# Deformable convolution sampled from x itself in transposed 32x32 strips, with the tap weights applied afterwards

## The chip, the cores and the metric

The kernel runs on all eight cores of one Trainium2 chip. Each core computes half of the output channels of one of four images; the cores do not exchange data. The metric is the device time of the slowest core in microseconds. A profile is one execution, taken on the slowest core.

## What is computed

The input x is 4 x 128 x 128 x 128 (image, channel, row, column) in float32. A first layer changes one 32x32 patch of each image (four small attention steps, each kept or not after a statistical test). The second layer, which the change concerns, is a bottleneck with a deformable 3x3 convolution:

```python
xd = relu(group_norm(w1 @ x))              # 32 channels, 128 x 128
off = conv3x3(xd, w_off)                   # 18 maps: (dy, dx) for each of 9 taps
for each pixel and tap k:                  # deform_conv
    py, px = y + ky + dy[k], x + kx + dx[k]
    sampled[k] = bilinear(xd, py, px)      # four corners, zero outside
o = einsum('bckhw,ock->bohw', sampled, w_def)   # sum over taps and channels
out = x + relu(group_norm(w3 @ (o + xd)))  # back to 128 channels
```

Where every offset is at most 1 in size, a tap's vertical position lies within three image rows, and both kernels have a fast path for that case. Another path, for larger offsets, is behind a flag (`phase3`) and is not entered with these inputs.

## The kernel before

`program` runs four phases one after the other, with a barrier between them. `phase1` loads x, runs the first layer and leaves xd before its normalisation in `xst` together with scale and shift `gn`. `phase2` is the main stage. `phase3` tests the flag. `phase4` normalises and stores.

`phase2` walks over 8 stripes (`CHUNKS`) of 16 image rows, and in a stripe over the rows one by one, in groups of four. Pixels of a row are the 128 partitions. The weights of the taps come first: for every row of xd, `fill_z` multiplies the row (stationary, in rounded pieces `xq`) by all 9 x 32 weight columns `wzq`, and ScalarE copies the result to `z` (`drain_z`, L993). The horizontal position is a "hat": `positions` (L1118) spreads the offsets of one tap to 128 source pixels x 512 target pixels, ScalarE takes the distance (L1030), and VectorE (L1214, six taps) or GpSimd (L950, three taps) makes min(distance, 1) - 1. Per image row TensorE then runs nine matmuls (L1165), one for each tap, with the 128x128 hat as the stationary operand and three rows of z (96 columns) as the moving one. A float32 matmul is two instruction records. VectorE multiplies the 27 x 32 results by the vertical weights `hy` (L1257, two instructions) and adds them up with one reduce (L1222). GpSimd adds xd to make `o2`; TensorE turns each group of four rows (L1081) and makes its Gram matrix (L1085), from which `phase4` works out the statistics of the last group norm without forming w3 @ o2. `fill_side` is what else shares the bank `ps_side`: the offset convolution (L1101) and the turning of the offsets (L1106).

The order on each engine is written out by hand: `row_events` and `side_uses` say between which taps of a row TensorE makes positions, z and side products, and the other engines have loops of the same form. `u_filled` and `u_drained` tie TensorE and VectorE together over two sets of banks, one image row each.

`phase4` computes the statistics, projects with `w3z` (L1524), scales on ScalarE (L1551), adds x on VectorE (L1583) and stores 16 times 256 KB.

In `phase1`, two forms of small tiles occur: L397 and L416 use 32 stationary columns and all 128 rows, one image in each column tile; L462 multiplies 32x32 by 32x32 for the four images, tile b of rows to tile b of columns, into four different PSUM banks (`lgs`). `load_shifted` and the copies at L265 prepare the first stripe. The first loads of GpSimd's queue are at L276.

## Time and profile before

| | us |
|---|---|
| median of three runs (705.05 to 709.49) | 707.34 |
| the profiled execution, slowest core | 704.41 |
| its span, first to last instruction, core 0 | 702.6 |
| spans of the eight cores | 688.1 to 702.6 |
| TensorE, VectorE, ScalarE, GpSimd busy | 589.2, 545.5, 343.7, 265.2 |
| mean granted TensorE clock, core 0 | 0.853 |

In the profile PE is TensorE's matmul side, PEld its weight loads, DVE VectorE, ACT ScalarE, POOL GpSimd and SP the queue that issues most transfers. L12 is line 12. A clock of 1.00 is 2.4 GHz and one of 0.50 is 1.2 GHz. Busy matmuls include their latency, so a busy PE need not be at its peak.

### The profile page before, as it was taken

The numbers are of one execution on the slowest core, as the hardware profiler recorded it, in microseconds if no ns is written. First come the engines' busy times: TensorE is split into PE (matmuls) and PEld (weight loads), VectorE is DVE, ScalarE is ACT, GpSimd is POOL, SyncE is SP. The second block draws the span as 40 slices with busy tenths as digits, with TensorE's granted clock in tenths as the row PEclk, the third lists the DMA queues.
The fourth block names the chain that finished last, engine by engine and source line by source line (L and its number), as shares of the span: only waits on it lengthen the run. The fifth ranks groups of instructions, "written<-read, shape, count | busy, mean of one in ns | idle before, by whom it ended". The sixth has DMA issues, their size and how long they took to land. (4 is left out here: it accounts for less than half of the span.)

```text
span 702.6 us, 13492 instructions; the slowest of 8 cores (688.1 to 702.6 us)
## 1 busy us (share of the span) xinstructions
PE 589.2 (84%) x5157; PEld 491.7 (70%) x5157; DVE 545.5 (78%) x920; ACT 343.7 (49%) x791; POOL 265.2 (38%) x190
## 2 busy tenths in 40 slices
PE   1778989647989799989989989989989999569555
PEld 0234434224779799988988989989989989569433
DVE  0344665467565969999999999999999999948924
ACT  0202312105654656766666658658567656324014
POOL 5100040001223654646556556646555544234000
PEclk9988768666766959989999989989989998858959
DMA  8969999700680600300419310121030000000037
GB/s 248 286 177 313 282 276 294 179 0 1 141 157 2 117 0 1 57 2 16 72 31 195 68 31 21 40 48 38 17 72 16 2 2 1 0 1 1 0 70 240
DMA packets 45300, 61.79 MB, mean 88 GB/s; under 512 B 5107, under 2 KB 34995, under 8 KB 44720
## 3 DMA queue, kind: packets, MB, share of 16 engines
q1 hardware_dynamic: 44576, 59.98, 34.0%
q8 instruction: 43, 0.70, 0.4%
q0 software_dynamic: 224, 0.54, 0.2%
q10 hardware_dynamic: 432, 0.37, 0.2%
q14 instruction: 25, 0.20, 0.1%
HBM read 53.27 MB, written 6.46 MB: 85 GB/s over the span
## 5 line engine op out<-in xcount | busy, mean ns | idle before, releaser
L1165 PEld LDWEIGHTS ps_u<-z,hats 128*128 128x128 f32 x2304 | 353.9, 211 | 15.4 <-issue 3.5
L1165 PE MATMUL ps_u<-z,hats 128*128 128x96 f32 x2304 | 349.3, 289 | 3.5 <-DVE prod L1257 3.5
L950 POOL TENSOR_SCALAR hats<-dist 128x512 f32<-128x512 f32 x93 | 184.6, 1985 | 135.4 <-ACT dist L1030 93.1
L1222 DVE TENSOR_REDUCE conv<-prod 128x32 f32<-128x864 f32 x128 | 210.0, 1641 | 0.0
L1030 ACT ACTIVATE dist<-ps_px 128x512 f32<-128x512 f32 x288 | 166.3, 595 | 61.8 <-PE ps_px L1118 56.2
L1257 DVE TENSOR_TENSOR prod<-ps_u,hy 128x480 f32<-128x480 f32 (+1 forms) x256 | 142.7, 598 | 10.7 <-PE ps_u L1165 9.6
L1118 PE MATMUL ps_px<-pxrows,sel 66*128 66x512 bf16 x288 | 120.7, 419 | 20.0 <-POOL hats L950 11.8
L1214 DVE TENSOR_SCALAR hats<-dist 128x512 f32<-128x512 f32 x195 | 91.4, 503 | 36.8 <-ACT dist L1030 36.3
L993 ACT ACTIVATE z<-ps_z 128x288 f32<-128x288 f32 x126 | 51.6, 410 | 39.1 <-PE ps_z L1078 38.5
L1118 PEld LDWEIGHTS ps_px<-pxrows,sel 66*128 66x128 bf16 x288 | 37.0, 129 | 29.6 <-issue 21.9
L1078 PE MATMUL ps_z<-wzq,xq 128*128 128x288 f32 x126 | 51.0, 405 | 1.9 <-ACT z L993 1.8
L397 PE MATMUL ps_y<-xr,w_in 128*32 128x480 f32 x256 | 44.0, 723 | 4.3 <-issue 2.5
L1101 PEld LDWEIGHTS ps_side<-woff,shifted 96*128 96x128 f32 x320 | 44.4, 204 | 0.0
L1101 PE MATMUL ps_side<-woff,shifted 96*128 96x150 f32 (+2 forms) x320 | 43.6, 295 | 0.0
L943 POOL TENSOR_TENSOR o<-conv,offs 128x128 f32<-128x128 f32 x32 | 19.6, 611 | 54.5 <-issue 36.3
L521 DVE BATCH_NORM_STATS2 y2stat<-ps_y 128x6 f32<-128x480 f32 x32 | 21.1, 658 | 23.3 <-PE ps_y L397 23.1
L312 POOL COPY shifted<-xres 32x2286 f32<-32x2286 f32 (+1 forms) x3 | 6.3, 2088 | 73.2 <-ACT xres L329 73.1
L416 PE MATMUL ps_k<-patch,proj 128*32 128x512 f32 x32 | 18.7, 717 | 15.6 <-DMA others<-in_patches 15.6
L999 ACT ACTIVATE gram<-ps_side 32x32 f32<-32x32 f32 x132 | 24.8, 188 | 13.8 <-PE ps_side L1085 12.0
L934 POOL TENSOR_TENSOR xq<-xs,xq 64x512 fp32r<-64x512 f32 x16 | 20.8, 1300 | 24.8 <-ACT xq L984 24.0
L329 ACT ACTIVATE xres<-ps_y 128x256 f32<-128x256 f32 x16 | 6.2, 384 | 48.6 <-PE ps_y L406 48.6
L934 POOL TENSOR_TENSOR xq<-xres,xq 64x512 fp32r<-64x512 f32 x12 | 15.5, 1288 | 37.6 <-ACT xq L984 37.3
(251 smaller groups left out, 568.4 us busy)
## 6 DMA issues: line engine op xcount, KB each, us to landing
xr<-in_x SPq DMA_DIRECT2D x16, 1920.0 KB, 12.6
shifted<-xd_padded SPq DMA_DIRECT2D x21, 320.0 KB, 5.6
xs<-xd_padded SPq DMA_DIRECT2D x64, 64.0 KB, 2.1
out<-y SPq DMA_DIRECT2D x16, 256.0 KB, 4.0
xres<-xd_padded SPq DMA_DIRECT2D x12, 256.0 KB, 7.5
xres<-in_xown SPq DMA_DIRECT2D x2, 1536.0 KB, 13.8
xd_padded<-xres SPq DMA_DIRECT2D x4, 520.0 KB, 7.3
others<-in_patches SPq DMA_DIRECT2D x1, 1536.0 KB, 13.8
```

What stands on the lines that cost most here:

```text
L397: mm = nc.tensor.matmul(ps_y2[IMG[b], h, 0:UNIT], wf, xr[:, j, b, h * UNIT:(h + 1) * UNIT], start=True, stop=True)
L934: in_turn(nc.gpsimd.tensor_tensor(xq[2 * IC:, t % 2, rows, :], piece_of(t, n)[2 * IC:], xq[2 * IC:, t % 2, rows, :], ALU.subtract), low_re ...
L950: in_turn(nc.gpsimd.tensor_scalar(hats[:, group % 2, k, :, :].rearrange("p r w -> p (r w)"), dist[:, (TAPS * group + k) % DISTS, :], 1.0, ...
L993: nc.scalar.activation(z[:, (t + 1) % 2, :, row, :], made, ACT.Copy).then_inc(z_drained, 1)
L1030: nc.scalar.activation(dist[:, q % DISTS, :], ps_px[:, q % 2, :], ACT.Abs).then_inc(px_drained, 1)
L1078: nc.tensor.matmul(z_bank(n)[:, 0:TAPS * IC], xq[:, (t + 1) % 2, row, :], wzq[:, :], start=True, stop=True).then_inc(z_filled, 1)
L1101: mm = nc.tensor.matmul(ps_side[:, OFFS * lo:OFFS * hi + OFFS], shifted[:, HALO - 1 + half * n + r, :], woff[:, lo - r + 2:hi - r + 3, :]. ...
L1118: nc.tensor.matmul(ps_px[:, q % 2, :], sel[:, k, :], pxrows[:, group // GROUPS % 2, GROUP * g:GROUP * g + GROUP, :].rearrange("p r w -> p ...
L1165: mm = nc.tensor.matmul(ps_u[:, i % 2, k // SPLITAT, n * K * IC:(n + 1) * K * IC], hats[:, g % 2, k, r, :], z[:, t % 2, k, i + ky:i + ky + ...
L1214: nc.vector.tensor_scalar(hats[:, group % 2, k, :, :].rearrange("p r w -> p (r w)"), dist[:, (TAPS * group + k) % DISTS, :], 1.0, -1.0, AL ...
L1222: nc.vector.tensor_reduce(conv[:, g % 2, r, :], prod[:, i % 2, :, :].rearrange("p m o -> p o m"), AX.X, ALU.add).then_inc(row_summed, 1)
L1257: done = nc.vector.tensor_tensor(prod[:, i % 2, lo:hi, :], ps_u[:, i % 2, bank, 0:(hi - lo) * IC].rearrange("p (m o) -> p m o", o=IC), ove ...
```

## The change

`phase2` samples xd first and applies the tap weights afterwards. A stripe of 16 rows is cut into four strips of 28 output columns, each read through a window of 32 columns (`WINDOW`, `STRIDE`), plus the 16 rightmost columns (`EDGE`), of which each of the four strips takes four rows. A strip's 32 partitions hold the 32 channels (`xw`, loaded by `load_strips`); VectorE's 32x32 block transpose (`turn`) puts the 32 columns of the window on the partitions (`xT`). The 512 output pixels of a strip lie along the free dimension: 16 x 28 and 4 x 16.

The offsets are convolved straight into that layout (L1001, L1006), cut into three bf16 parts on GpSimd (`cut`) and moved by DMA to where they can be multiplied (`place_cuts`). For each of the nine taps TensorE makes two products (`offsets`): horizontal distances `ps_d` and vertical offsets `ps_y`. ScalarE makes |distance| (`distance`) and two forms of the vertical offset (`fall`); VectorE makes the hat (`triangle`), GpSimd its negative (`positive`), and VectorE three products (`weigh`): hat times the weight of the row above, the own row and the row below. They are the `planes`.

`sample` runs twice for each of the three kernel rows of a stripe. Its stationary operand is one image row of one strip, 32 columns by 32 channels; the moving one is the planes of three horizontal taps and of up to three target rows, up to 3 x 3 x 28 columns. The three vertical contributions add up in PSUM. The four strips ("quads") use four tile rows; for half of the blocks (`TURN`) the tile column is shifted by one. The blocks of a pair are issued alternately. `keep` copies the sampled values to `vs`, and `add_taps` multiplies by the block-diagonal weights `wbd` and adds all nine taps up in `ps_sum`. `add_up` adds xd. `fill` with "h" multiplies by w3 in this stage already; h stays in `h_all`, its statistics come from bn_stats (`count`), and `phase4` has neither the Gram matrix nor the projection. x is loaded into `xres` during this stage. `phase1` loads other constants and the first strips.

The core of the diff (the steps of `fill` and `count`, the schedule tables and the removed code of rows, z and Gram matrices are left out):

```diff
+WINDOW = 32
+STRIDE = WINDOW - 4
+MAIN = ROWS * STRIDE
+EDGE = W - 4 * STRIDE
+EDGE_FROM = W - WINDOW + HALO
...
+XW_SETS = 3
+PLANE_SETS = 3
+BLOCKS = [("main", 0, 6), ("main", 6, 11), ("main", 11, 16), ("rest", 0, 4)]
+PAIRS = ((0, 1), (2, 3))
+TURN = (0, 1, 0, 1)
...
+                def load_strips(t):
+
+                    if t >= XW_SETS:
+                        sp.wait_ge(sums_ready, t - XW_SETS + 1)
+                    row = t * ROWS + PADROWS - HALO
+                    for q in range(4):
+                        line = slice(IC * q, IC * q + IC)
+                        for at, first_row, rows, col in ((0, row, ZROWS, STRIDE * q + 1 - HALO), (ZROWS * WINDOW, row + GROUP * q, EDGE_ROWS, EDGE_FROM + 1)):
+                            place = first_row * PW + col
+                            sp.dma_start(xw[line, t % XW_SETS, at:at + rows * WINDOW].rearrange("p (r j) -> p r j", j=WINDOW),
+                                         pattern(xdp[:, place:place + 1], (PW, rows), (1, WINDOW))).then_inc(xw_loaded[t % XW_SETS], 16)
...
+                def place_cuts(t):
+
+                    sp.wait_ge(cut_step, CUTS * (t + 1))
+                    if t >= 2:
+                        sp.wait_ge(y_filled, TAPS * (t - 1))
+                    for to, first in ((pxd, 0), (pyd, TAPS)):
+                        for q in range(4):
+                            line = WINDOW * q
+                            sp.dma_start(to[line:line + SPLIT * TAPS, t % 2, :],
+                                         cuts[line + first:line + first + TAPS, :, :].rearrange("p n w -> p (n w)")).then_inc(px_loaded, 16)
...
+                def positive(s):
+
...
+                    pool.wait_ge(hat_ready, s + 1)
+                    at_least(pool, planes_ready, s - 1)
+                    in_turn(nc.gpsimd.tensor_scalar(hatp[:, s % 2, :], hat[:, s % 2, :], -1.0, 1.0, ALU.mult, ALU.mult), hatp_ready, s + 1)
...
+                def cut(t, stage):
...
+                        in_turn(nc.gpsimd.tensor_copy(cuts[:, 0, :], x36[:, :]), cut_step, number_)
+                    elif stage == 1:
+                        in_turn(nc.gpsimd.tensor_tensor(left[:, :], x36[:, :], cuts[:, 0, :], ALU.subtract), cut_step, number_)
+                    elif stage == 2:
+                        in_turn(nc.gpsimd.tensor_copy(cuts[:, 1, :], left[:, :]), cut_step, number_)
+                    else:
+                        in_turn(nc.gpsimd.tensor_tensor(cuts[:, 2, :], left[:, :], cuts[:, 1, :], ALU.subtract), cut_step, number_)
...
-                def hat(group, k):
-                    last_done()
-                    pool.wait_ge(px_drained, TAPS * group + (k + 1))
-                    at_least(pool, u_filled, GROUP * group - GROUP)
-                    in_turn(nc.gpsimd.tensor_scalar(hats[:, group % 2, k, :, :].rearrange("p r w -> p (r w)"), dist[:, (TAPS * group + k) % DISTS, :],
-                                                    1.0, -1.0, ALU.min, ALU.add), *hats_made(group, k))
...
+                def distance(s):
+                    act.wait_ge(d_filled, s + 1)
+                    at_least(act, hat_ready, s - 1)
+                    nc.scalar.activation(away[:, s % 2, :], ps_d[:, :], ACT.Abs).then_inc(away_ready, 1)
+
+                def fall(s):
+                    act.wait_ge(y_filled, s + 1)
+                    at_least(act, planes_ready, s - 1)
+                    nc.scalar.activation(ydown[:, s % 2, :], ps_y[:, :], ACT.Copy)
+                    nc.scalar.activation(ady[:, s % 2, :], ps_y[:, :], ACT.Abs).then_inc(y_ready, 1)
+
+                def keep(n):
+                    act.wait_ge(v_filled, n + 1)
+                    at_least(act, taps_added, n - 1)
+                    for g in PAIRS[n % 2]:
+                        done = nc.scalar.activation(vs[:, V_AT[g]:V_AT[g + 1]], ps_v[:, g, 0:K * WIDTHS[g]], ACT.Copy)
...
+                def offsets(s):
+                    t, k = divmod(s, TAPS)
+                    pe.wait_ge(px_loaded, 16 * PLACED * (t + 1))
+                    at_least(pe, away_ready, s)
+                    nc.tensor.matmul(ps_d[:, :], sel2[:, 0, k, :], pxd[:, t % 2, :], start=True, stop=True).then_inc(d_filled, 1)
+                    at_least(pe, y_ready, s)
...
+                    t, ky = divmod(u, K)
+                    pe.wait_ge(v_kept, n + 1)
+                    if ky == 0 and pair == 0:
+                        at_least(pe, sums_ready, t)
+                    for g in PAIRS[pair]:
+                        for kx in range(K):
+                            mm = nc.tensor.matmul(ps_sum[:, SUM_AT[g]:SUM_AT[g + 1]], wbd[:, TURN[g], K * ky + kx, :],
+                                                  vs[:, V_AT[g] + kx * WIDTHS[g]:V_AT[g] + (kx + 1) * WIDTHS[g]],
+                                                  start=(ky == 0 and kx == 0 and g == 0), stop=False, skip_group_check=True)
...
+                def sample(n):
+                    u, pair = divmod(n, 2)
+                    t, ky = divmod(u, K)
+                    pe.wait_ge(planes_ready, K * (u + 1))
+                    pe.wait_ge(turned, t + 1)
+                    at_least(pe, v_kept, n - 1)
+                    steps = []
+                    for g in PAIRS[pair]:
+                        kind, i0, i1 = BLOCKS[g]
+                        steps.append([(g, r) for r in range(i0 + ky, i1 + ky + 2)])
+                    for g, r in (step for both in zip_longest(*steps) for step in both if step):
+                        kind, i0, i1 = BLOCKS[g]
+                        width, base, at = (STRIDE, 0, 0) if kind == "main" else (EDGE, MAIN, ZROWS * WINDOW)
+                        top = r - HALO - ky
+                        lo, hi = max(0, i0 - top), min(K - 1, i1 - 1 - top)
+                        out = ps_v[:, g, 0:K * WIDTHS[g]].rearrange("p (k w) -> p k w", k=K)[:, :, (top + lo - i0) * width:(top + hi + 1 - i0) * width]
+                        for q in range(4):
+                            part = slice(WINDOW * q, WINDOW * q + WINDOW)
+                            quad = (q + TURN[g]) % 4
+                            moving = pattern(planes[part, u % PLANE_SETS, 0, lo, base + (top + lo) * width:base + (top + lo) * width + 1],
+                                             (K * BANK, K), (BANK + width, hi - lo + 1), (1, width))
+                            mm = nc.tensor.matmul(out[IC * quad:IC * quad + IC], xT[part, t % 2, at + r * WINDOW:at + (r + 1) * WINDOW], moving,
+                                                  start=(r == i0 + ky), stop=False, skip_group_check=True)
+                    mm.then_inc(v_filled, 1)
...
+                def weigh(s, a):
+
+                    u, kx = divmod(s, K)
+                    target = planes[:, u % PLANE_SETS, kx, a, :]
+                    if a == 0:
+                        dve.wait_ge(hatp_ready, s + 1)
+                        nc.vector.scalar_tensor_tensor(target, ydown[:, s % 2, :], 0.0, hatp[:, s % 2, :], ALU.max, ALU.mult).then_inc(planes_ready, 1)
+                    elif a == 1:
+                        nc.vector.scalar_tensor_tensor(target, ady[:, s % 2, :], -1.0, hat[:, s % 2, :], ALU.add, ALU.mult)
...
+                    weigh(s, 2)
+                    weigh(s, 1)
+                    if s + 1 < SLOTS:
+                        triangle(s + 1)
+                    weigh(s, 0)
+                    if t < LAST and k == REACH_AT + CUT_LATER(t):
+                        reach(t + 1)
+                    if t < LAST and k == TURN_AT:
+                        turn(t + 1)
+                    if k == ADD_AT - TAPS and t:
+                        add_up(t - 1)
+                    if k == 0 and t >= 2:
+                        count(t - 2, 0)
```

TensorE in the middle of the main stage, before: one image row and the start of what follows it (ps_px are hat positions, ps_z the tap weighting of a later row, ps_side the turning of a finished group).

```order
L1118 MATMUL ps_px<-pxrows,sel 128x512
L1165 MATMUL ps_u<-z,hats 128x96 x3
L1118 MATMUL ps_px<-pxrows,sel 128x512
L1165 MATMUL ps_u<-z,hats 128x96 x3
L1118 MATMUL ps_px<-pxrows,sel 128x512
L1165 MATMUL ps_u<-z,hats 128x96 x2
L1078 MATMUL ps_z<-wzq,xq 128x288
L1165 MATMUL ps_u<-z,hats 128x96
L1081 MATMUL ps_side<-ident,o 128x128
```

After, on the same engine, a kernel row of an inner stripe: second tap's positions, first half of the sampling, next positions, weighting of the half before, and the start of the second half (x4 are the four strips, x8 two blocks of four).

```order
L1023 MATMUL ps_d<-pxd,sel 128x512
L1025 MATMUL ps_y<-pyd,sel 128x512
L1061 MATMUL ps_v<-planes,xT 32x3x28 x8
L1061 MATMUL ps_v<-planes,xT 32x3x56 x8
L1061 MATMUL ps_v<-planes,xT 32x3x84 x28
L1061 MATMUL ps_v<-planes,xT 32x3x56 x8
L1061 MATMUL ps_v<-planes,xT 32x3x28 x8
L1023 MATMUL ps_d<-pxd,sel 128x512
L1025 MATMUL ps_y<-pyd,sel 128x512
L1035 MATMUL ps_sum<-vs,wbd 128x140 x3
L1035 MATMUL ps_sum<-vs,wbd 128x64 x3
L1061 MATMUL ps_v<-planes,xT 32x3x28 x4
```

The nine stationary hats of a row are gone; 60 and 52 matmuls with 32x32 stationary tiles stand in their place, with the weighting of an earlier half between them.

VectorE in the middle of the main stage, before: one image row and the beginning of the next.

```order
L1214 TENSOR_SCALAR hats<-dist 128x512 x2
L1257 TENSOR_TENSOR prod<-ps_u,hy 128x480
L1257 TENSOR_TENSOR prod<-ps_u,hy 128x384
L1222 TENSOR_REDUCE conv<-prod 128x32
L1214 TENSOR_SCALAR hats<-dist 128x512 x2
```

After: one tap and what is placed behind it in an inner stripe (far is the largest offset, sums the result of the stripe before).

```order
L1107 SCALAR_TENSOR_TENSOR planes<-ydown,hat 128x512
L1101 SCALAR_TENSOR_TENSOR planes<-ady,hat 128x512
L1091 TENSOR_SCALAR hat<-away 128x512
L1099 SCALAR_TENSOR_TENSOR planes<-ydown,hatp 128x512
L1134 TENSOR_REDUCE far<-x 128x1
L1123 TENSOR_TENSOR sums<-ps_sum,xw 128x448
L1125 TENSOR_TENSOR sums<-ps_sum,xw 128x64
```

The multiplies no longer read TensorE's results: they make what TensorE streams, and stand ahead of it. The reduce per image row is gone.

## Rows read from the trace of the kernel before

**Rows 1.** By stretch: from:to, length, busy us (instructions) per engine, clock, DMA share, GB/s.
```profile
165.00:183.00 18.00, 15.04 (x61) 9.31 (x62) 15.74 (x27) 12.34 (x23) 3.41 (x1) 0.69 0.22 46
183.00:265.50 82.50, 74.98 (x455) 70.76 (x455) 53.83 (x88) 46.12 (x107) 34.23 (x22) 0.73 0.43 79
265.50:660.50 395.00, 363.46 (x2785) 347.36 (x2783) 376.89 (x560) 239.42 (x573) 206.11 (x131) 0.92 0.17 33
660.50:674.60 14.10, 1.76 (x8) 1.01 (x6) 6.24 (x7) 1.88 (x10) 0.43 (x1) 0.69 0.01 3
674.60:702.60 28.00, 18.48 (x136) 11.60 (x136) 12.91 (x25) 9.84 (x9) 0.00 (x0) 0.80 0.69 193
```

**Rows 2.** Page, costliest groups: shapes, count; busy us, mean ns; idle before, releaser.
```profile
L950 POOL TENSOR_SCALAR hats<-dist 128x512 f32<-128x512 f32 x93 | 184.6, 1985 | 135.4 <-ACT dist L1030 93.1
L1222 DVE TENSOR_REDUCE conv<-prod 128x32 f32<-128x864 f32 x128 | 210.0, 1641 | 0.0
L1030 ACT ACTIVATE dist<-ps_px 128x512 f32<-128x512 f32 x288 | 166.3, 595 | 61.8 <-PE ps_px L1118 56.2
L1257 DVE TENSOR_TENSOR prod<-ps_u,hy 128x480 f32<-128x480 f32 (+1 forms) x256 | 142.7, 598 | 10.7 <-PE ps_u L1165 9.6
...
L1214 DVE TENSOR_SCALAR hats<-dist 128x512 f32<-128x512 f32 x195 | 91.4, 503 | 36.8 <-ACT dist L1030 36.3
```

**Rows 3.** Timeline of TensorE, one image row: start us, us, instruction, count.
```profile
400.03 0.38 PE L1118 MATMUL ps_px<-pxrows,sel 66*128 66x512 bf16 x1
400.25 0.58 PE L1165 MATMUL ps_u<-z,hats 128*128 128x96 f32 x4
...
401.13 1.92 PE L1165 MATMUL ps_u<-z,hats 128*128 128x96 f32 x16
```

**Rows 4.** Timeline of TensorE in the first stage, tiles of 32 columns.
```profile
60.13 1.20 PE L397 MATMUL ps_y<-xr,w_in 128*32 128x480 f32 x8
...
125.30 0.24 PE L462 MATMUL ps_q<-qT,kT 32*32 32x32 f32 x4
125.48 0.70 PE L397 MATMUL ps_y<-xr,w_in 128*32 128x480 f32 x4
```

**Rows 5.** Line 462, 29.0 to 30.3 us: ns min/median/max, first and last start.
```profile
L462 PE MATMUL ps_k<-qT,kT x64: 191/191/212, 29.1 to 30.2; 32*32 32x32 f32 x64
```

**Rows 6.** By stretch, as rows 1: stretches of one clock each.
```profile
72.00:95.00 23.00, 21.76 (x326) 9.95 (x318) 14.39 (x31) 6.20 (x12) 1.84 (x1) 0.81 0.93 293
201.60:222.00 20.40, 19.30 (x87) 18.11 (x86) 8.71 (x13) 9.45 (x22) 6.05 (x5) 0.50 0.34 55
363.00:413.00 50.00, 46.56 (x385) 44.43 (x384) 49.83 (x75) 33.56 (x81) 29.38 (x18) 1.00 0.53 106
413.20:420.00 6.80, 6.80 (x33) 6.61 (x32) 6.80 (x11) 3.02 (x8) 3.74 (x3) 0.50 0.00 0
683.00:694.50 11.50, 11.50 (x108) 7.30 (x104) 7.68 (x7) 7.58 (x7) 0.00 (x0) 1.00 0.73 205
```

**Rows 7.** Timeline of GpSimd and VectorE where both work at once.
```profile
339.34 1.37 POOL L934 TENSOR_TENSOR xq<-xs,xq 64x512 fp32r<-64x512 f32 x1
...
339.16 1.83 DVE L1214 TENSOR_SCALAR hats<-dist 128x512 f32<-128x512 f32 x2
...
351.85 1.92 POOL L950 TENSOR_SCALAR hats<-dist 128x512 f32<-128x512 f32 x1
...
351.97 0.70 DVE L1200 SCALAR_TENSOR_TENSOR hy<-hy 128x144 f32<-128x144 f32 x1
```

**Rows 8.** Groups of VectorE by shape, the whole span.
```profile
L562 DVE STREAM_TRANSPOSE qT<-qs 128x512 f32<-128x512 f32 x8 | 5.5, 696 | 1.1 <-ACT qs L343 0.9
...
L1230 DVE TENSOR_TENSOR xq<-dist,xq 64x512 fp32r<-64x512 f32 x3 | 2.1, 690 | 0.1
```

**Rows 9.** Page, DMA issues: count, KB each, us to landing.
```profile
others<-in_patches SPq DMA_DIRECT2D x1, 1536.0 KB, 13.8
```

**Rows 10.** Timeline of the SP queue, the output.
```profile
684.71 14.63 SPq L1515 DMA_DIRECT2D out<-y  x16
```

935 lines of the change are left out of this document (361 added, 574 removed).

## The prediction

> **What bounds the kernel now.** I read the stretches by stage first. The main stage, in which the eight stripes of 16 image rows are sampled, takes 82.5 us for the first stripe and 395 us for the other seven, 56.4 us each, of a span of 702.6 us [rows 1]. In those seven VectorE is busy 376.9 of 395 us and TensorE 363.5: the two take turns at every image row. Then the costliest groups [rows 2]: per image row VectorE has one reduce of 864 values (1.64 us), two multiplies out of PSUM (598 ns each on average) and 1.5 hat pieces (503 ns), about 3.6 us with the small work, or 58 us in 16 rows: it sets the pace. TensorE's timeline shows why it is nearly as full: a float32 matmul is two passes, and 16 passes of only 96 columns take 1.92 us, so 109 ns each once the 0.28 us of the last is taken off [rows 3]; the load of 128 float32 stationary columns lasts longer than the 80 ns that 96 columns stream (by the price below). The clock was 1.00 from 363 to 413 us and 0.50 from 413.2 to 420 us [rows 6]; the page's clock line shows one such dip in each stripe. Behind the main stage stand 14.1 us of last groups and barrier and 28.0 us of normalisation and output [rows 1].
>
> **Prices from before.** With 256 columns and two tiles of 64 stationary columns side by side, 108 passes took 11.5 us at clock 1.00 [rows 6]: 213 ns a pass and tile, so 0.83 ns a column and pass, 1.66 ns a column of a float32 matmul. Tiles do run side by side: eight passes of 480 columns onto four column tiles took 1.20 us [rows 4], where one tile alone would need 8 x 0.40 us even at full clock. Four 32x32 tiles on the diagonal do too: 64 passes per name, 128 in all, in 29.1 to 30.2 us, 8.6 ns each, the rows of ps_q being like those of ps_k [rows 5].
>
> **The change, on TensorE, per stripe at clock 1.00.** Sampling: per kernel row, two halves. In a half two blocks run on different tiles (TURN), four quads each, so eight tiles. The longer block of the first half streams 3 x 28 x 3 x 6 = 1512 columns per tile, 2.52 us; that of the second 1260 columns, 2.10 us. Three kernel rows give 13.9 us, with 6% for the ends of short matmuls 14.7. Weighting: 24 passes a kernel row, six each of 168, 140, 140 and 64 columns: 140, 117, 117 and (the load) 109 ns, 2.9 us, times three 8.7. Positions: 18 bf16 matmuls; one started 0.22 us ahead of the next instruction [rows 3], so 3.9 us. Offset convolution: three times 512 columns on four column tiles side by side, 2.6 us. The projection h: 16 matmuls of 112 and 4 of 64 columns on one tile at a time, 3.4 us. Some 14 changes between tile shapes at 0.17 us, the gap from the last 32x32 pass (125.30) to the next 128x32 (125.48) [rows 4]: 2.4 us. Together **35.7 us**. This goes away: the 2304 passes of L1165, z, turn, gram.
>
> **VectorE and GpSimd per stripe.** Nine taps, each three scalar_tensor_tensor on 128x512 from SBUF and one tensor_scalar. The nearest row is a tensor_tensor of 512 columns, 690 ns [rows 8]; back to back less, since the 256 multiplies of L1257 are busy 142.7 us and not 256 x 598 ns [rows 2], 41 ns less each or about 80 for the one of a pair that is followed at once: I take 0.61, and 0.33 for the tensor_scalar: 2.16 us a tap. GpSimd negates each hat, 1.99 us [rows 2] while VectorE works. They disturb each other: two tensor_scalar on VectorE took 1.83 us, the second not ending before GpSimd's tensor_tensor of 1.37 us was over, and a scalar_tensor_tensor of 144 columns took 0.70 us beside a GpSimd tensor_scalar, but ended 1.1 us before it [rows 7]. So a GpSimd tensor_scalar holds VectorE up only in part; from that row about 0.42 us at its start, and I assume as much at its end: 0.85 a tap. Nine taps: 27.1 us. The cuts of the offsets on GpSimd hold it up 3.6 us (two tensor_tensor in full, two copies in part); transpose of 896 columns (696 ns for 512 [rows 8], so 1.2), the sums 0.8, statistics 1.3 and reach 0.6 are 3.9. Together **34.6 us**. ScalarE: 27 pieces of 595 ns [rows 2], copies of v about 6 us, three drains 1.8: 24 us, hidden.
> By the Trainium skill ("SBUF — State Buffer", section "SBUF: two separate sides") the port pair of the two is "an exclusive lock, not a bandwidth split", held for the whole instruction. For the tensor_tensor the trace agrees; for the tensor_scalar the 0.70 us row does not.
>
> **Pace.** TensorE's 35.7 us is just the longer, both nearly full. I add 2 us of waiting: the positions of the next stripe need its convolution, four GpSimd cuts and eight DMAs, which come about when TensorE gets there (behind that wait stand its weighting and sampling, and ScalarE and VectorE wait for its positions). And I keep one dip to half clock per stripe, 6.8 us long as now, 3.4 us lost. **41.1 us** a stripe, 328.8 for eight, and 6 us for the first kernel rows at half clock.
>
> **The rest.** Head: GpSimd's first loads grow from 0.4 to 2.6 MB by their shapes (now sel, fixed, w36, wbd) beside the patches, which now land after 13.8 us [rows 9] and hold up the first matmul; at the stage's some 240 GB/s at most 9.4 us, at least 0, I take 5. Preparation of the main stage, now 18 us [rows 1]: convolution 6, drain and cuts to 10.7, eight DMAs to about 17, then first tap 4.4 and two more taps 6: 27.4 us, 9.2 more. Strips for stripe 0 are loaded inside the first stage. Tail: after the last sampling 6.5 us (weighting, sum, projection, statistics), barrier 4.7, statistics chain 5.5, first part 1.3, then the 4 MB of output, which bound the end before (14.63 us of issues and their landing, 17.5 us [rows 10]); 35.5 us against 42.1 now. The 16.3 us of projection matmuls there lay beside that output, so their going is worth little.
> Sum: 164.9 + 5 + 27.4 + 328.8 + 6 + 35.5 = 567.6 us of span, 1.8 around it: 569.4 in place of the profiled execution's 704.4. The median of the runs is 2.9 us (0.4%) above that execution; I say 571.
>
> **Rivals.**
> A, VectorE and GpSimd in turn, the lock in full or GpSimd starved between back-to-back VectorE work: 2.16 + 1.92 = 4.1 us a tap, 44 us a stripe, 47 with waits: 571 + 8 x 5.9 = 618. For it: the 1.83 us row; against: the 0.70 us row [rows 7]. This is what the skill's rule above would give.
> B, blocks that share a row of tiles run one after the other: 4.62 + 3.06 = 7.7 us a kernel row for 4.9: 8.3 more a stripe, 638. Against: four moving streams through all 128 rows side by side [rows 4].
> C, clock at 0.81 as in the dense stretch from 72 to 95 us [rows 6]: 35.7 becomes 43.9, 637. For it: float32 weighting is as dense as that; against: 363 to 413 us ran at 1.00.
> D, slower: the four quads of a block write one PSUM bank from four different rows of tiles and exclude each other. The diagonal passes of before went to four different banks (lgs), so nothing in the trace excludes it. Then a half takes four times as long, 55.4 us of sampling for 14.7, and the total is 571 + 326 = 897. It decides from about 17 us more a stripe, if sampling takes over 31.7 us, less than 3.7 of eight tiles' work at a time.
> The Trainium skill ("TensorEngine Tiling (Array Packing)", section "Restrictions and Gotchas") says that different row tiles cannot access the same PSUM bank simultaneously; taken to the letter that is D, 897 us. No run here shows it yet.
> E, slower too: the clock does not come up. From 201.6 to 222 us it stayed at 0.50 though TensorE was busy 19.3 of 20.4 us [rows 6], and 32x32 tiles use half of the array. TensorE then needs 71.4 us a stripe: 571 + 8 x 30.3 = 813.
> F, better: no dip, no wait, 36 us a stripe: 530.
>
> **Chances.** Forecast (540 to 600) 0.46, A 0.15, B 0.06, C 0.09, F 0.12, D 0.06, E 0.04, 0.02 for anything near no change. About 1% is what a measurement of this kernel tells from no change; faster by more than that is forecast, A, B, C and F: 0.88, within 1% 0.02, slower 0.10. Range 500 to 700: it takes in F with no head cost, C and B together, A with a poor head; D and E stay out.
>
> **What would show it.** Per stripe 38 to 44 us between the first sampling matmuls; a half of sampling at 2.5 us and eight matmul records started within one of their durations (D: 10 us a half; B: 4.6); scalar_tensor_tensor at 0.65 to 0.7 us with some at 1.1 (A: most at 1.1 or more, VectorE full and TensorE idle before its samples for planes); clock 1.00 with a dip a stripe (C, E by the clock itself); 27 us from the second stage's start to the first sample. TensorE busy under 70% of the main stage, or a pace set by DMA waits for px_loaded over 4 us a stripe, would make the reasoning wrong even with a time in the range.

## The result and the profile after

The changed kernel takes 583.58 us (median of 4 runs, 583.02 to 584.14), the kernel before 706.19 (4 runs) on the same chip: a ratio of 0.826, 95% interval 0.821 to 0.830. The profiled execution took 583.71 us with a span of 581.9, on core 6. The forecast was 571 in a range of 500 to 700, with a span of 567.6. In some runs the cores of one die show a lower granted clock and take longer; the medians in this document are of all runs, the ratios and intervals leave such runs out, and experiments 2 and 8, with one and two of four runs left, have no ratio.

First the stretches by stage, as in [rows 1]: from:to, length, busy us per engine, clock, DMA share, GB/s. The first convolution matmul starts at 167.3 us, the first sampling matmul at 197.8, the last ends at 538.8.

```profile
0.00:167.30 167.30, 114.65 (x1720) 51.45 (x1721) 79.89 (x212) 34.91 (x72) 18.20 (x27) 0.80 0.73 226
167.30:197.80 30.50, 10.76 (x63) 2.97 (x64) 14.22 (x22) 10.19 (x19) 6.90 (x8) 0.52 0.70 136
197.80:538.80 341.00, 278.03 (x6628) 227.13 (x6677) 206.45 (x317) 152.07 (x315) 104.27 (x97) 0.88 0.22 45
223.50:483.30 259.80, 211.71 (x5038) 175.15 (x5080) 165.42 (x250) 120.91 (x251) 86.61 (x78) 0.89 0.27 54
538.80:553.30 14.50, 6.52 (x65) 6.14 (x64) 2.15 (x5) 1.94 (x4) 0.00 (x0) 0.93 0.01 3
553.30:581.90 28.60, 0.58 (x2) 0.50 (x2) 13.92 (x31) 11.61 (x17) 0.00 (x0) 0.50 0.64 148
```

The fourth line is six stripes, from one arrival of positions to the seventh: 43.3 us each, where the kernel before needed 56.4. In them TensorE is busy 35.3 us a stripe, VectorE 27.6 (from 53.8), ScalarE 20.2. No engine is full.

The page's costliest groups, which answer to [rows 2]:

```profile
L1061 PE MATMUL ps_v<-planes,xT 32*32 32x252 f32 (+5 forms) x5376 | 128.4, 312 | 0.0
L893 POOL TENSOR_SCALAR hatp<-hat 128x512 f32<-128x512 f32 x72 | 74.9, 1040 | 230.8 <-DVE hat L1091 212.5
...
L1025 PE MATMUL ps_y<-pyd,sel 128*128 128x512 bf16 x72 | 30.9, 429 | 82.4 <-DMA pyd<-cuts 65.0
L1035 PE MATMUL ps_sum<-vs,wbd 128*128 128x140 f32 (+2 forms) x576 | 87.0, 307 | 0.0
L1107 DVE SCALAR_TENSOR_TENSOR planes<-ydown,hat 128x512 f32<-128x512 f32 x72 | 64.8, 901 | 0.8 <-ACT ady L947 0.6
...
L1099 DVE SCALAR_TENSOR_TENSOR planes<-ydown,hatp 128x512 f32<-128x512 f32 x72 | 49.2, 683 | 11.5 <-POOL hatp L893 11.5
```

The line to stop at is the third: TensorE stood 65.0 us before a position matmul, for the transfers that place the offset cuts (pyd). One of the eight waits is that of the preparation (15.1 us); the other seven are the boundaries of the stripes, 49.9 us. TensorE's timeline at one of them shows the wait and what the clock does behind it:

```profile
254.92 2.76 PE L1061 MATMUL ps_v<-planes,xT 32*32 32x84 f32 x120
267.29 0.63 PE L1025 MATMUL ps_y<-pyd,sel 128*128 128x512 bf16 x1 [9.61 <-DMA pyd<-cuts]
267.72 2.78 PE L1035 MATMUL ps_sum<-vs,wbd 128*128 128x140 f32 x12
...
280.47 1.49 PE L1035 MATMUL ps_sum<-vs,wbd 128*128 128x140 f32 x12
281.89 2.34 PE L1061 MATMUL ps_v<-planes,xT 32*32 32x84 f32 x104
...
311.05 0.63 PE L1025 MATMUL ps_y<-pyd,sel 128*128 128x512 bf16 x1 [7.63 <-DMA pyd<-cuts]
```

The same twelve weighting matmuls take 2.78 us right behind the wait and 1.49 later: the half-clock dip of a stripe is still there, but it now begins in the wait. By stretch: the wait, what stands behind it, and the rest of the stripe (columns as above):

```profile
257.68:267.29 9.61, 0.01 (x1) 0.13 (x2) 1.16 (x2) 0.00 (x0) 0.00 (x0) 0.68 0.56 133
267.29:271.00 3.71, 3.71 (x16) 3.49 (x16) 2.64 (x4) 2.47 (x5) 0.93 (x1) 0.50 1.18 238
271.00:303.42 32.42, 31.47 (x829) 25.45 (x833) 23.85 (x37) 17.78 (x37) 13.84 (x12) 0.99 0.15 26
```

So a stripe is 36.1 us of work, some 1.8 of it lost at clock 0.50, and at the first six boundaries 7 to 10 us of standing. Why the positions are late is seen on GpSimd, VectorE and SyncE's queue:

```profile
296.26 0.21 DVE L1125 TENSOR_TENSOR sums<-ps_sum,xw 128x64 f32<-128x64 f32 x1
296.45 1.63 POOL L908 TENSOR_TENSOR cuts<-left,cuts 128x512 bf16<-128x512 f32 x1
296.49 3.98 SPq L835 DMA_DIRECT2D xw<-xd_padded  x8
300.52 1.96 SPq L866 DMA_DIRECT2D xres<-in_xown  x2
302.58 3.34 SPq L846 DMA_DIRECT2D pxd<-cuts  x4
305.96 3.20 SPq L846 DMA_DIRECT2D pyd<-cuts  x4
```

The cuts are done at 298.1 us. SyncE stood at the strips (xw), which wait for the sums of an earlier stripe (ready at 296.5), and then issued those eight transfers and two of the residual ahead of the cuts: 4.5 us. The eight issues of the cuts take another 6.6, landing 1.9; TensorE goes on at 311.05. No strips stand ahead at the first boundary, where the wait was 7.50 us, and at the last, where it was only 3.18 us.

One more wait of TensorE lies inside the last stripe: 6.13 us up to 508.29 us, for the vertical offsets of a tap (ady), with the sampling half behind it at 5.14 us in place of 2.76. Experiment 6 shows where it comes from.

In the tail the output goes out in 32 transfers, where [rows 10] had 16 in 14.63 us:

```profile
559.32 20.45 SPq L1397 DMA_DIRECT2D out<-h_all  x32
```

### The profile page after: what moved, and what is told of

It is laid out like the page before. It is cut to its first block and busy times, and to the rows that moved or that the text cites. A ratio compares the mean times of both kernels' runs of the same rounds, so it can differ in the third digit from the quotient of the medians.

```text
span 581.9 us, 19085 instructions; the slowest of 8 cores (572.3 to 581.9 us)
## 1 busy us (share of the span) xinstructions
PE 410.5 (71%) x8469; PEld 288.2 (50%) x8520; DVE 316.6 (54%) x584; ACT 210.7 (36%) x426; POOL 129.4 (22%) x132
## 5 line engine op out<-in xcount | busy, mean ns | idle before, releaser
L1061 PE MATMUL ps_v<-planes,xT 32*32 32x252 f32 (+5 forms) x5376 | 128.4, 312 | 0.0
L893 POOL TENSOR_SCALAR hatp<-hat 128x512 f32<-128x512 f32 x72 | 74.9, 1040 | 230.8 <-DVE hat L1091 212.5
L1061 PEld LDWEIGHTS ps_v<-planes,xT 32*32 32x32 f32 x5376 | 99.4, 107 | 30.9 <-issue 9.3
L941 ACT ACTIVATE away<-ps_d 128x512 f32<-128x512 f32 x72 | 43.3, 602 | 143.0 <-remote 142.8
L1035 PEld LDWEIGHTS ps_sum<-vs,wbd 128*128 128x128 f32 x576 | 87.6, 212 | 8.3 <-issue 2.1
L1035 PE MATMUL ps_sum<-vs,wbd 128*128 128x140 f32 (+2 forms) x576 | 87.0, 307 | 0.0
L1107 DVE SCALAR_TENSOR_TENSOR planes<-ydown,hat 128x512 f32<-128x512 f32 x72 | 64.8, 901 | 0.8 <-ACT ady L947 0.6
L1101 DVE SCALAR_TENSOR_TENSOR planes<-ady,hat 128x512 f32<-128x512 f32 x72 | 57.6, 800 | 0.0
L1099 DVE SCALAR_TENSOR_TENSOR planes<-ydown,hatp 128x512 f32<-128x512 f32 x72 | 49.2, 683 | 11.5 <-POOL hatp L893 11.5
L953 ACT ACTIVATE vs<-ps_v 128x504 f32<-128x504 f32 (+1 forms) x96 | 42.8, 513 | 9.4 <-PE ps_v L1061 9.4
L947 ACT ACTIVATE ady<-ps_y 128x512 f32<-128x512 f32 x72 | 44.0, 611 | 0.0
L1014 PE MATMUL ps_side<-sums,w3r 128*64 128x112 f32 x256 | 30.5, 296 | 1.6 <-DVE sums L1125 0.9
L424 PE MATMUL ps_k<-patch,proj 128*32 128x512 f32 x32 | 18.7, 715 | 18.1 <-DMA others<-in_patches 18.1
L1001 PE MATMUL ps_side<-shifted,w 96*32 96x448 f32 x192 | 23.5, 584 | 3.1 <-ACT shifted L961 3.1
## 6 DMA issues: line engine op xcount, KB each, us to landing
others<-in_patches SPq DMA_DIRECT2D x1, 1536.0 KB, 16.3
```

What stands on the lines that cost most here:

```text
L893: in_turn(nc.gpsimd.tensor_scalar(hatp[:, s % 2, :], hat[:, s % 2, :], -1.0, 1.0, ALU.mult, ALU.mult), hatp_ready, s + 1)
L941: nc.scalar.activation(away[:, s % 2, :], ps_d[:, :], ACT.Abs).then_inc(away_ready, 1)
L947: nc.scalar.activation(ady[:, s % 2, :], ps_y[:, :], ACT.Abs).then_inc(y_ready, 1)
L953: done = nc.scalar.activation(vs[:, V_AT[g]:V_AT[g + 1]], ps_v[:, g, 0:K * WIDTHS[g]], ACT.Copy)
L1014: nc.tensor.matmul(target[:, :, STRIDE * q:STRIDE * q + STRIDE], w3[:, q, :], sums[:, GROUP * b * STRIDE:GROUP * (b + 1) * STRIDE], start= ...
L1035: mm = nc.tensor.matmul(ps_sum[:, SUM_AT[g]:SUM_AT[g + 1]], wbd[:, TURN[g], K * ky + kx, :], vs[:, V_AT[g] + kx * WIDTHS[g]:V_AT[g] + (kx ...
```

## The experiments

Theory: TensorE's own work paces a stripe, and what comes on top is the late positions, late through the order of SyncE's queue and the place of the convolution. Rivals: only one of the two; the dip that comes back once the wait is gone; and for the sizes, rivals A, B and D of the prediction. Medians are of 4 runs or more; the kernel before beside them ran at 705 to 709 us (709.01 beside experiments 1 to 4, 706.19 beside the changed kernel, so a difference between these two sets is uncertain by 2 to 3 us). Kernel 3 is the kernel of experiment 3, and so on; each profile is of the slowest core of its run, and that is not always the same core.

**1. SyncE's order.**

```
                     load_shifted(t + 2)
-                if t + 3 <= LAST:
-                    load_strips(t + 3)
+                if 3 <= t + 2 <= LAST:
+                    load_strips(t + 2)
```

> SyncE issues the strips of stripe t+2 (and the residual's loads) after the offset cuts of the next stripe, not before them. Theory (the positions arrive late because SyncE's queue stands at strips that wait for the sums of the stripe: cuts were done at 298.1 us, but their first transfer was issued at 302.6): the wait of TensorE for the positions falls by about 4.5 us in each of six stripes, from 7.5 to 3, and the time from 583.6 to about 557 to 560. Rival 1 (the convolution comes too late, the queue is not what counts): within 1% of 583.6. Rival 2 (the half-clock dip, which now lies in the wait, comes back beside the work): half of the gain, about 572.

Measured: 561.47 us, ratio 0.790 (0.786 to 0.794). The waits of TensorE (us in total, times, longest), and then SyncE's queue in the timeline:

```profile
PE ps_y L1025 <- DMA pyd<-cuts: 41.5, 8, 14.5
```
```profile
297.43 3.34 SPq L846 DMA_DIRECT2D pxd<-cuts  x4
300.81 3.20 SPq L846 DMA_DIRECT2D pyd<-cuts  x4
304.05 1.56 SPq L824 DMA_DIRECT2D shifted<-xd_padded  x3
305.66 7.67 SPq L835 DMA_DIRECT2D xw<-xd_padded  x8
```

The wait fell by 23.5 us in sum, 65.0 to 41.5, and the time by 22.1: somewhat less than the theory's 24 to 27, as strips stood ahead at five boundaries and not six, and neither rival. From stripe 3 on 3 us of wait are left.

**2. The convolution earlier.** The convolution two halves earlier, and with it the cuts and the reach:

```
-CONV_STEP = lambda t: 0 if t else 1
+CONV_STEP = lambda t: -2 if t else 1
-CUT_AT = {5: (0, 1), 6: (2, 3)}
+CUT_AT = {2: (0, 1), 3: (2, 3)}
...
```

> The offset convolution of the next stripe, its cuts on GpSimd and its reach run two sampling halves (some 10 us) earlier; SyncE's queue keeps its order. Theory (queue): the cuts are done 10 us earlier, but their transfers still stand behind the strips that wait for the sums, so the transfers start as late as before and the time stays at 583.6 within 1%. Rival 1 (the place of the convolution decides): the wait for the positions goes in full, 7.5 us in seven stripes, about 531 to 540.

Measured: 577.22 us, 1.1% less than 583.58, no interval for the ratio. GpSimd and SyncE's queue:

```profile
286.14 1.48 POOL L907 TENSOR_TENSOR cuts<-left,cuts 128x512 bf16<-128x512 f32 x1
...
298.63 2.23 SPq L865 DMA_DIRECT2D xres<-in_xown  x2
300.96 3.34 SPq L845 DMA_DIRECT2D pxd<-cuts  x4
```

The cuts are done at 287.6, and their transfers still start at 301: they stand 13.3 us behind the strips. That is the theory's picture. But the theory said no change, and the gain is just outside its 1%. At the last boundary no strips stand ahead, and its wait of 3.18 us is gone: seven waits for pyd are left, not eight. The expectation had overlooked it. The rest of the gain is within the uncertainty between the sets.

**3. Both.**

> Both edits. Theory: no wait for the positions is left in stripes 2 to 7; a stripe takes what TensorE has in it, 36.1 us at clock 1.00, so the time falls by 6 x 7.5 = 45 us to about 539 if the clock stays at 1.00. Rival 2 (the clock dip, which now lies in the wait, comes back beside the work, 3.4 us a stripe): about 560. Then VectorE or GpSimd may be next: under 36 us a stripe is not possible in any of them.

Measured: 530.11 us (529.62 to 537.08), ratio 0.752 (0.745 to 0.759): 53.5 us less than the changed kernel, more than the two alone (22.1 and 6.4) and more than the 45 expected. TensorE's timeline and three stretches (columns as in the table by stage) of this kernel:

```profile
220.05 0.61 PE L1022 MATMUL ps_d<-pxd,sel 128*128 128x512 bf16 x1 [7.10 <-DMA pyd<-cuts]
...
266.87 2.76 PE L1060 MATMUL ps_v<-planes,xT 32*32 32x84 f32 x120
...
301.22 2.76 PE L1060 MATMUL ps_v<-planes,xT 32*32 32x84 f32 x120
...
453.72 0.61 PE L1024 MATMUL ps_y<-pyd,sel 128*128 128x512 bf16 x1 [7.68 <-ACT ady L946]
454.26 5.26 PE L1060 MATMUL ps_v<-planes,xT 32*32 32x84 f32 x120
```
```profile
232.00:440.00 208.00, 206.40 (x5154) 164.84 (x5137) 168.26 (x256) 122.16 (x255) 80.41 (x78) 1.00 0.31 61
453.72:459.50 5.78, 5.78 (x122) 3.46 (x123) 5.49 (x9) 2.16 (x5) 1.86 (x2) 0.50 0.02 4
232.00:484.00 252.00, 242.72 (x6055) 194.36 (x6041) 187.09 (x287) 138.57 (x288) 87.17 (x86) 0.98 0.26 51
```

The first halves of the same kernel row of two neighbouring stripes start 34.35 us apart. From 232 to 440 us TensorE is busy 206.4 of 208 us at clock 1.00: at the boundaries from the second on neither wait nor dip is left, and rival 2 falls. The waits for the cuts at the boundaries went from 49.9 us to 7.1, which is 42.8, and the half clock behind six of them, some 1.8 us each, went too: together about the 53.5 us, where the expectation had left the clock out. The wait at the first boundary, where the convolution keeps its place, stays (7.10 us), and so does the other one, inside the last stripe (7.68 us), with 5.8 us at clock 0.50 behind it.

**4. The output in 16 transfers.**

```
-for n in range(PARTS):
-    sp.wait_ge(out_ready, n + 1)
+for n in range(CHUNKS):
+    sp.wait_ge(out_ready, 2 * n + 2)
     for h in range(2):
-        place = HCHUNK * (2 * (n // 2) + h) + BANK * (n % 2)
-        sp.dma_start(out[:, place:place + BANK], h_all[OWN * h:OWN * h + OWN, n * BANK:(n + 1) * BANK]).then_inc(out_stored, 16)
+        place = HCHUNK * (2 * n + h)
+        sp.dma_start(out[:, place:place + HCHUNK], h_all[OWN * h:OWN * h + OWN, n * HCHUNK:(n + 1) * HCHUNK]).then_inc(out_stored, 16)
```

> The output goes out in 16 transfers of 1024 columns in place of 32 of 512. Theory (SyncE's issue of 0.64 us each sets the tail: 20.45 us for 32, where 16 took 14.6 in the kernel before): the tail shrinks by about 5 us, to 578. Rival (the bytes set it: HBM write of 4 MB): no change, 583.6 within 0.3%.

Measured: 579.65 us, ratio 0.817 (0.814 to 0.821). SyncE's queue:

```profile
558.85 14.29 SPq L1397 DMA_DIRECT2D out<-h_all  x16
```

6.2 us less of issues and 3.9 us less in all (the ratio, 0.826 to 0.817, makes it 5.9). The bytes are the same, so the issues of 0.64 us set most of the end.

**5. A longer operation on GpSimd.** On kernel 3:

```
-nc.gpsimd.tensor_scalar(hatp[:, s % 2, :], hat[:, s % 2, :], -1.0, 1.0, ALU.mult, ALU.mult)
+nc.gpsimd.tensor_scalar(hatp[:, s % 2, :], hat[:, s % 2, :], 1.0, -1.0, ALU.min, ALU.mult)
```

> Made on a3_both (530.1 us, no wait for the positions, 34.3 us a stripe). GpSimd makes the positive hat by min and multiply in place of two multiplies (same values); if that form takes 1.9 us as GpSimd's min and add did in the kernel before, in place of 0.93, this is the load on the shared port that the prediction assumed. Theory (the port is held only in part, TensorE paces): VectorE gets about 0.4 us a tap slower at most and the time stays at 530 within 2%. Rival A of the prediction (the port is held for the whole instruction): 2.16 + 1.92 = 4.1 us a tap and 44 to 47 us a stripe, so about 610 to 630. If the form takes 0.93 us all the same, the time says nothing on A, and GpSimd's time of before came from something else.

Measured: 536.52 us, ratio 0.756 (0.750 to 0.762), 6.4 above kernel 3. The groups of this kernel:

```profile
L892 POOL TENSOR_SCALAR hatp<-hat 128x512 f32<-128x512 f32 x72 | 161.5, 2243 | 107.3 <-DVE hat L1090 88.6
L1106 DVE SCALAR_TENSOR_TENSOR planes<-ydown,hat 128x512 f32<-128x512 f32 x72 | 67.9, 943 | 0.8 <-ACT ady L946 0.6
```

The form with min takes 2.24 us on average, the form with two multiplies 0.93. VectorE's operation beside it went only from 899 ns (kernel 3) to 943, and VectorE's busy time from 316.1 to 315.4 us: the longer operation holds it up no more than the short one. On core 5 a single one, from 303.00 to 305.23 us, had two BATCH_NORM_STATS2 of VectorE beside it and a scalar_tensor_tensor that started at 304.57 and took 0.67 us. Rival A needed 610 us or more, and is out at GpSimd's full load too. What does grow is VectorE's wait for the positive hat, 10.5 to 15.0 us; that this is where the 6.4 us come from is likely, not shown.

**6. No GpSimd beside the hats.** On kernel 3, the positive hat on ScalarE, one tap behind (the first cut of a stripe now waits for the planes instead, to stay in its place):

```
+nc.scalar.activation(hatp[:, s % 2, :], hat[:, s % 2, :], ACT.Copy, scale=-1.0)
```

> Made on a3_both. The positive hat is made on ScalarE (copy with scale -1), GpSimd has the cuts alone. Theory: the scalar_tensor_tensor on VectorE that begins beside GpSimd's hat (899 ns on average) falls to about 680, VectorE gets some 15 us shorter in sum, and the time stays at 530 within 1%, since TensorE paces; ScalarE goes to about 30 us a stripe of 34. Rival (VectorE's hats are on TensorE's path here and there): 5 to 10 us faster. Rival (ScalarE, in order, waits for hats and brings its copies of the samples late): slower, 540 to 560.

Measured: 523.67 us, ratio 0.738 (0.733 to 0.742), 6.4 below kernel 3. A group of its instructions, and then TensorE's timeline:

```profile
L1110 DVE SCALAR_TENSOR_TENSOR planes<-ydown,hat 128x512 f32<-128x512 f32 x72 | 51.1, 710 | 0.6 <-ACT ady L945 0.6
```
```profile
223.37 0.61 PE L1026 MATMUL ps_d<-pxd,sel 128*128 128x512 bf16 x1 [3.71 <-DMA pyd<-cuts]
```

The price of the shared port is the difference of VectorE's busy time, 316.1 to 299.8 us: 0.23 us a tap. The time fell where the theory saw nothing to gain, by what the first rival had said (5 to 10 us). The records of the sampling matmuls, first and last start, of kernel 3 and then of this one, show where:

```profile
L1060 PE MATMUL ps_v<-planes,xT x5376: 201/301/623, 194.7 to 484.1; 32*32 32x252 f32 x71, 32*32 32x168 f32 x44, 32*32 32x84 f32 x43, 32*32 32x96 f32 x15
```
```profile
L1064 PE MATMUL ps_v<-planes,xT x5376: 201/301/622, 202.4 to 478.0; 32*32 32x252 f32 x71, 32*32 32x84 f32 x44, 32*32 32x168 f32 x42, 32*32 32x96 f32 x16
```

The main stage is 13.8 us shorter, 275.6 us or 8 x 34.4. Most of that is one place in kernel 3, the wait inside the last stripe. GpSimd and VectorE there:

```profile
443.09 0.38 POOL L920 PARTITION_ALL_REDUCE farall<-farmax  x1 [6.25 <-issue]
451.15 1.81 POOL L892 TENSOR_SCALAR hatp<-hat 128x512 f32<-128x512 f32 x2 [7.68 <-issue]
451.80 0.69 DVE L1098 SCALAR_TENSOR_TENSOR planes<-ydown,hatp 128x512 f32<-128x512 f32 x1 [10.49 <-POOL hatp L892]
```

GpSimd makes the maximum of all offsets once, in the last stripe, and stands before and behind it with nothing to wait for in the profile. The positive hats stand behind it in GpSimd's order, VectorE waits for them 10.49 us, ScalarE for VectorE, and TensorE for ScalarE 7.68 us. With the hats on ScalarE nobody waits there: from the last kernel row of the seventh stripe to the first of the eighth kernel 3 takes 17.44 us (starts at 436.82 and 454.26) and kernel 6 takes 9.36 (441.27 and 450.63), 8.1 less; the next kernel row, no longer at half clock, takes 11.13 for 13.63. These are 10.6 of the 13.8 us. The other 3.3 us lie before, where the wait at the first boundary went from 7.10 to 3.71. So what the first rival had right is the path over the hats; their load on VectorE is not what cost the time. But the main stage starts 7.7 us later (experiment 9).

**7. The same tiles for both blocks.** On kernel 3:

```
-TURN = (0, 1, 0, 1)
+TURN = (0, 0, 0, 0)
```

> Made on a3_both. TURN is 0 for all four blocks: the two blocks of a half write from the same four tiles, so the half streams 2772 or 1848 columns and passes per tile in place of 1512 and 1260 at most. Theory (eight tiles run at the same time, four here, at 0.83 ns a column and pass): 4.6 and 3.1 us for a half where 2.7 and 2.3 us stand now, 8 us more a stripe, 34.3 to 42.5, the total about 596. Rival (eight tiles are not used together, something else such as issue, 32 MATMULs in some 0.4 us, sets a half): 530 within 2%.

Measured: 599.63 us, ratio 0.838 (0.827 to 0.848). TensorE's timeline:

```profile
303.01 3.33 PE L1060 MATMUL ps_v<-planes,xT 32*32 32x84 f32 x104
...
310.57 4.90 PE L1060 MATMUL ps_v<-planes,xT 32*32 32x84 f32 x120
```

From start to the next instruction's start a kernel row's halves are 4.83 and 3.26 us, where two sets of tiles need 2.70 and 2.27: the eight tiles do work at the same time. Since all four quads of a block, in four rows of tiles, write one bank here as well, and 2772 columns take 4.83 us and not four times 4.6, the bank does not exclude them: D is refuted, and B with it. From the first to the last start of a sampling matmul the eight cores took 353.7 to 356.9 us, where those of kernel 3 took 284.5 to 289.4: some 68 us is what the second set of tiles is worth.

**8. More for the start and the end.** Kernel 3 with the output of experiment 4 and the weighting's 1.2 MB loaded last instead of first (the counts of loads that go with it are left out):

```
-for dst, src in ((sel32, a["sel"]), (fixed, a["fixed"]), (w36[:, :, :], a["w36"]), (wbd[:, :, :, :], a["wbd"])):
+for dst, src in ((sel32, a["sel"]), (fixed, a["fixed"]), (w36[:, :, :], a["w36"])):
...
-for dst, src in ((w3[:, :, :], a["w3v"]), (same[:, :], a["same"]), (g3[:, :], a["g3"].unsqueeze(1)), (b3[:, :], a["b3"].unsqueeze(1))):
+for dst, src in ((w3[:, :, :], a["w3v"]), (same[:, :], a["same"]), (g3[:, :], a["g3"].unsqueeze(1)), (b3[:, :], a["b3"].unsqueeze(1)), (wbd[:, :, :, :], a["wbd"])):
```

> Made on a3_both: output in 16 transfers, and the 1.2 MB of weighting weights loaded on SyncE's queue behind the images in place of GpSimd's at the very start. Theory: 530.1 less 4 for the output (583.6 to 579.7 in a4) and less 1 to 2.5 at the start (the patches landed 2.5 us later than in the kernel before): 524 to 525. Rival (the early loads are hidden anyway, or the weights now come late for the main stage): 526 or more.

Measured: 526.80 us, 3.3 below kernel 3, no more than the output alone gave (3.9). The patches are waited for 18.4 us in place of 18.6: the early load of these weights costs nothing that this shows. What made the patches 2.5 us later than before (TensorE waits 18.1 us for them in the changed kernel, 15.6 in the kernel before) is open.

**9. The best combination, and a gap on GpSimd.** Kernel 6 with 16 output transfers, then also with the first y positions issued on ScalarE's queue, then also with 4 or 24 small memsets on GpSimd ahead of the first cut.

```
+act.wait_ge(cut_step, CUTS)
+for q in range(4):
+    line = WINDOW * q
+    act.dma_start(pyd[line:line + SPLIT * TAPS, 0, :],
+                  cuts[line + TAPS:line + 2 * TAPS, :, :].rearrange("p n w -> p (n w)")).then_inc(px_loaded, 16)
...
+for n in range(24):
+    last_done()
+    in_turn(nc.gpsimd.memset(left[:, 0:8], 0.0), padded, n + 1)
```

> a3_both with the output in 16 transfers and the positive hat on ScalarE. Theory: the gains lie in different stages and add up, 530.1 - 4 - 6.4 = 519 to 520. Rival (ScalarE, now fuller, or the same few microseconds counted twice): 522 or more.

> e1_combined, and the four transfers of the y positions of the first stripe alone are issued on ScalarE's queue beside the four of the x positions on SyncE's. Theory (eight issues, 8.4 us in a row, stand between the cuts and the first positions): the first sampling comes 3 to 4 us earlier, 516 to 517. Rival (the transfers share the engines with the store of xd_padded and land no earlier): within 1 us of e1_combined.

> e2_two_queues with four memsets of 8 columns on GpSimd while it waits for the first offsets. In b2_hat_on_act, e1 and e2 GpSimd stood 7 us between its first cut and the next, with nothing to wait for in the profile; in a3_both it stood 0.3 us there. Theory (the gap sits at a fixed place in GpSimd's stream of instructions, as a fetch of code would, and the edit moved it onto the path): shifted by four instructions it falls into the idle time ahead of the cut, the first sampling comes some 6 us earlier, and the time is about 510. Rival (the gap belongs to that tensor_tensor, the first of its kind after a long idle time): 516 as in e2, gap at the same place.

> The same with 24 memsets. Theory: as with four, if four were enough to move the gap ahead of the cut, else this one does and four do not; about 510. Rival: 516, the gap at the same tensor_tensor. If both kernels lie at 516 but the gap is gone, the chain beside it (the x positions' transfers behind the store of xd_padded) is as late.

Measured: 518.28 us (ratio 0.730, 0.721 to 0.738), 516.34 (0.730, 0.725 to 0.734), 512.63 (0.726, 0.721 to 0.731) and 511.00 (0.725, 0.722 to 0.727). The first is what the theory summed. The second cannot be told from it: the ratios are the same. Of the memsets the theory is refuted. GpSimd's timeline with 24 of them (core 0):

```profile
160.02 7.92 POOL L904 MEMSET left<- 128x8 f32 x24 [62.91 <-POOLq L264]
168.16 0.61 POOL L894 CAST cuts<-x 128x512 bf16<-128x512 f32 x1 [0.22 <-ACT x L929]
175.89 1.14 POOL L896 TENSOR_TENSOR left<-x,cuts 128x512 f32<-128x512 f32 x1 [7.12 <-issue]
```

The 7 us still stand at the same tensor_tensor, after the first cut, as they do in kernels 6 and 9 without memsets; kernels with the positive hat on GpSimd have 0.32 us there. So it is no fixed count of instructions ahead of it. Kernels with the positive hat on GpSimd have gaps of the same kind around their PARTITION_ALL_REDUCE instead (6.25 and 7.68 us in kernel 3); moving the hats took those off the path and brought this one onto it: from the first cut to the first sampling matmul kernel 3 takes 24.8 us (169.88 to 194.70) and kernel 6 takes 30.8 (171.64 to 202.45), which is most of the 7.7 us. What causes the gaps was not found, and the intervals of the last three kernels overlap: that the memsets help at all is not shown. The last one is faster than both kernels in any case, 0.725 of the time before.

## Why the prediction was right, and where it was not

The sign, TensorE's work as what paces a stripe and the main prices held. The waiting was mis-sized by more than the limit that the prediction itself set, the tail by 7.6 us, and one wait was left out; that the total is near is in part luck.

- **TensorE's work, 35.7 us a stripe.** Right to 4%: 34.35 us where nothing is waited for (kernel 3). Its parts: sampling 3 x (2.70 + 2.27) = 14.9 us for 14.7; weighting 1.42 + 1.66 a kernel row (starts in the changed kernel: 280.47 to 281.89, 284.60 to 286.26), 9.2 a stripe for 8.7. The rest is 10.2 for 12.3 (of the 34.35), so positions, convolution, projection and the changes of tile shape together were priced too high.
- **Tiles side by side (B, D).** Right; experiment 7 prices it at some 68 us of main stage, close to B's 67. The Trainium skill ("TensorEngine Tiling (Array Packing)", "Restrictions and Gotchas") would have kept four rows of tiles off one bank; these runs show them on it at the same time, without a loss.
- **The waiting, "2 us", and "one dip to half clock per stripe, 3.4 us lost".** This is the step that failed. The wait is 7.1 us on average at the seven boundaries (49.9 us), and 1.8 us go at half clock behind it. The sum said 5.4 a stripe, and 43.3 was measured for 41.1, so the errors partly cancel: work 1.35 too high, waiting and clock together 3.6 too low. The sentence that the offsets "come about when TensorE gets there" was never worked out. From the convolution's end at 289.1 us to the positions at 311.05 pass 22 us; TensorE had 14.3 us of other work. Two things make it so long, and the trace of before had the material for both: eight issues at 0.8 us are 6.6 us, and in SyncE's queue ten other transfers, the first of them waiting for the sums, stand ahead. Experiments 1 to 3 settle it: each edit alone gains 22.1 and 6.4 us, both gain 53.5. By the prediction's own test (waits for px_loaded over 4 us a stripe) its reasoning was wrong in this step, though the time lies in its range.
- **The dip.** Kept "as now", though it depends on the wait: with no wait the clock stays at 1.00 from 232 to 440 us of dense work (kernel 3). Rivals C and E are out. Rival F, no dip and no wait, named the mechanism of kernel 3, not of this kernel; that its 530 us is kernel 3's time too is luck, as that has 34.35 us a stripe for F's 36 and two waits and a longer tail against it.
- **The maximum over all offsets, at nothing.** The prediction has no term for it. GpSimd stands 5.59 us ahead of its one PARTITION_ALL_REDUCE and 6.79 behind it, the hats stand behind that, and TensorE waits 6.13 us in the last stripe and runs the next half at half clock. The trace of before has it too: GpSimd stands 5.7 us ahead of the same instruction (L969) and 7.4 behind it, and TensorE waits 11.8 us for the hat that follows (L950).
- **VectorE and GpSimd, 34.6 us a stripe.** Too high: VectorE is busy 27.6. A scalar_tensor_tensor back to back is 0.60 us between starts, as taken (0.61). The port costs 0.23 us a tap (experiment 6) in place of 0.85, since GpSimd's negation takes 0.93 us, not 1.99: the price was read from a tensor_scalar of the same size but with min and add [rows 2]. With a form of 2.24 us (experiment 5) VectorE's busy time stays the same. The rule of the Trainium skill ("SBUF — State Buffer", "SBUF: two separate sides"), an exclusive lock for the whole instruction, is not what these tensor_scalars show; that was right. The conclusion that VectorE was "nearly full" was not: with 16.3 us less of it (experiment 6) the main stage got only 3.3 us shorter outside the last stripe.
- **Head 5, preparation 27.4.** Measured 2.4 and 30.5, and the first sampling starts at 197.8 for 197.3. The two errors cancel. In the preparation the eight DMAs landed 19.4 us after its start, not 17: here, too, the issues (5.24 + 3.20 us) were priced low.
- **Tail 35.5.** Measured 43.1. Most of it is one term: the 32 issues of output take 20.45 us, and the prediction had used the 14.63 of 16 issues, though the diff cuts the parts in half. Experiment 4 gives some 4 us of it back. The last weighting, sum and projection took 9.5 us to the last statistics for 6.5; in it the second half of the projection waits 0.69 us for the first to be copied out of their one bank, and the rest of the difference was not taken apart.

With core 6's numbers: 2.6 less in the head, 3.1 more in the preparation, 6.2 in the main stage, 7.6 in the tail, 14.3 us in all, the difference of 581.9 and 567.6.

## What to carry to other kernels

A small result that goes round by several engines and a DMA queue needs its own sum, from producer to consumer, set beside the work that covers it. In it every transfer counts with its issue (0.6 to 0.8 us here), and a transfer that waits for something holds up all behind it in its queue, needed or not. Look for a short wait that also costs clock, and for two delays in a row on the same chain: here one alone gave 22.1 us, the other 6.4, and both 53.5. And an instruction that an engine does only once is worth a look at the gaps around it, if others wait for what stands behind it: in kernel 3 it cost 10.6 us in a single stripe.
